# Gate biases moved into ScalarE's tanh, and the start of the kernel put in a new order

## The diff under test

The 16 products of one row that put the gate biases into PSUM go, with their load. The bias, halved on VectorE, is given to ScalarE's tanh, which therefore runs once for each channel tile (the bias is one value for each partition) instead of once for both. The r gate of half 0 gets one PSUM bank for each channel tile, and its decay step runs tile by tile. Two more dummy products stand at the start, two between the first and second set of gate products, three before the tiles of the idle experts. The Gelu table is loaded first, and the exponential of softplus is a power on GpSimd, so ScalarE changes its table one time less before the first tanh. The reciprocal root of the first layer norm's first half is a power on GpSimd instead of ScalarE's root and VectorE's reciprocal. `gated_x(1)` and `step_input(1)` now stand ahead of `first_apply` on VectorE. Many steps behind that are in another order on every engine.

```diff
+            return ring[2][:, c * P:(c + 1) * P] if g else ring[c][:, 0:P]     # gate_out, half 0
 # sync
-            sp.dma_start(bias_row[:], gate_rows).then_inc(gate_rows_loaded.sem, 16)
-            sp.wait_ge(part_zero.sem, part_zero.nth())
 # tensor: gate_products
-                        last = pe.matmul(..., start=False, stop=c == CT - 1 and kt == CT - 1)
-                last.then_inc(signal[h].sem, 1)
+                        last = pe.matmul(..., start=kt == 0, stop=kt == CT - 1)
+                    last.then_inc(signal[h].sem, 1)
 # tensor: order
-            keep_warm(6)
-            gate_biases(0, 0)
-            gate_biases(0, 1)
-            gate_biases(1, 0)
+            keep_warm(8)
             gate_products(0, 0)
+            keep_warm(2)
             gate_products(1, 0)
             gate_products(0, 1)
-            gate_biases(1, 1)
+            turn_x0(0)
             gate_products(1, 1)
             output_biases()
+            keep_warm(3)
             idle(0, 4)
-            turn_x0(0)
             idle(4, 8)
...
+            idle(16, NB1)
             turn_x1_half(0)
             turn_x1_half(1)
-            idle(16, NB1)
             down(0)
 # scalar
+            def gate(h, g, c):
+                act.wait_ge(gate_bias.sem, gate_bias.nth())
+                act.wait_ge(ready[h].sem, ready[h].nth(c if h == 0 and g == 0 else CT - 1))
+                b = g * CT + c
+                act.activation(dst[:, c, at(h)], gate_out(h, g, c), ACT.Tanh, bias=half_b[:, b:b + 1], scale=0.5)
-            exp_table()
-            softplus_exp()
-            attention_decay_tanh()
-            early_gelu_table()
-            gelu_of_b1()
-            gate_table()
-            gate(0, 0)
+            first_gelu_table()
+            gelu_of_b1()
+            attention_decay_tanh()
+            exp_table()
+            gate(0, 0, 0)
+            gate(0, 0, 1)
+            decay_tanh(0)
             decay_exp(0)
-            gate(1, 0)
-            decay_tanh(0)
-            gate(0, 1)
+            gate(1, 0, 0)
+            gate(1, 0, 1)
+            gate(0, 1, 0)
             decay_tanh(1)
+            gate(0, 1, 1)
             decay_exp(1)
-            first_root_table()
+            sqrt_table()
             root(0)
+            root(1)
             bias_copy()
-            root(1)
-            first_root_of(0)
             gelu_table()
-            gate(1, 1)
+            gate(1, 1, 0)
+            gate(1, 1, 1)
 # vector
+            def first_step(c):
+                dve.tensor_scalar(step_s[:, c, at(0)], th_r[:, c, at(0)], 1.0, c4[:, c:c + 1], ALU.add, ALU.mult)
 # softplus
+                dve.tensor_scalar(half_b[:, :], vec[:, V_BA:V_BA + 2 * CT], 0.5, None, ALU.mult)
+                dve.wait_ge(lam_exp.sem, lam_exp.nth())
 # first_mean
+                dve.tensor_scalar(rs[0][:, 0, 0:1], mv[0][:, 0, 1:2], EPS, None, ALU.add)
 # order
-            first_inverse()
+            gated_x(1)
+            step_input(1)
             first_apply(0)
             first_apply(1)
+            scan(1, 0)
             first_copy(0)
             first_copy(1)
-            gated_x(1)
-            step_input(1)
-            scan(1, 0)
             scan(1, 1)
 # gpsimd
+            def lambda_exp():
+                pool.tensor_tensor(ser[:, 1, :], e_base[:, :], ser[:, 0, :], ALU.pow)
             clear()
+            lambda_exp()
+            shared_tenth()
+            rstd(0, 0)
+            clear_gates()
```

More of the change, by code:

```diff
@@ L1 @@
+import math
 import concourse.bass as bass
@@ L25 @@
 ROUTE, R_SHIFT, R_DIFF = 19, 2, 15
-POOL_ONE = 4
+POOL_ONE = 5
 HAD_STEPS = 3
@@ L170, in program @@
         PER = {"scanned": CT, "route": ROUTE, "hid_z": NT, "hid_ready": NT, "out_z": OUTS, "combined": OUTS, "kv_scanned": 2 * CT}
-        PER |= {n: 0 for n in ("ln0_var", "ln0_stats", "y_ready", "y_turned", "x1_ready", "x1_turn", "x1_copied")}
+        PER |= {n: 0 for n in ("ln0_stats", "y_ready", "y_turned", "x1_ready", "x1_turn", "x1_copied")}
+        PER |= {n: CT for n in ("r_z", "i_z", "r_tanh", "i_tanh", "s_ready")}
         PER |= {n: FT for n in ("ff_z", "ff_tanh", "ff_silu", "ff_ready")}
@@ L177, in S2 @@
             return [Signal(name, 1, sem, h * PER.get(name, 1)) for h in range(HALVES)]
-        vec_loaded, cst_loaded, gate_a_loaded, gate_x_loaded, gate_rows_loaded = (
-            S(n, 16) for n in ("vec_loaded", "cst_loaded", "gate_a_loaded", "gate_x_loaded", "gate_rows_loaded"))
+        vec_loaded, cst_loaded, gate_a_loaded, gate_x_loaded = (
+            S(n, 16) for n in ("vec_loaded", "cst_loaded", "gate_a_loaded", "gate_x_loaded"))
+        gate_bias, lam_ready, lam_exp = S("gate_bias"), S("lam_ready"), S("lam_exp")
         bias_z, bias_ready, ones_ready = S("bias_z"), S("bias_ready"), S("ones_ready")
-        first_var, first_root = S("first_var"), S("first_root")
         dense_loaded, w2_loaded, ew2a_loaded, ew2b_loaded, ew1a_loaded, ew1b_loaded, core_loaded, attn_loaded, w1_loaded, w3_loaded = (
@@ L219, in gate_out @@
         def gate_out(h, g, c):
-            return gate_bank[h][g][:, c * P:(c + 1) * P]
+            if h:
+                return (upto, outs[1])[g][:, c * P:(c + 1) * P]
+            return ring[2][:, c * P:(c + 1) * P] if g else ring[c][:, 0:P]
         def piece(q):
@@ L258, in _ @@
         def _(pe):
[L259 to L266, removed]
             def gate_products(h, g):
@@ L276, in gate_products @@
                         col = (c * CT + kt) * P
-                        last = pe.matmul(gate_out(h, g, c), heads[g][:, col:col + P], x[h][:, kt, :], start=False, stop=c == CT - 1 and kt == CT - 1)
-                last.then_inc(signal[h].sem, 1)
+                        last = pe.matmul(gate_out(h, g, c), heads[g][:, col:col + P], x[h][:, kt, :], start=kt == 0, stop=kt == CT - 1)
+                    last.then_inc(signal[h].sem, 1)
             def keep_warm(n):
@@ L288, in output_biases @@
                 pe.wait_ge(b2_loaded.sem, b2_loaded.nth())
-                pe.matmul(bias_out, ones[:], bias_part[:, ROW_BIAS:ROW_COLS], start=True, stop=True).then_inc(bias_z.sem, 1)
+                pe.wait_ge(ones_ready.sem, ones_ready.nth())
+                pe.matmul(bias_out, ones[0:E + 1, :], bias_part[0:E + 1, ROW_BIAS:ROW_COLS], start=True, stop=True).then_inc(bias_z.sem, 1)
             def hadamard(q):
@@ L317, in idle @@
                     pe.wait_ge(cst_loaded.sem, 16)
-                    pe.matmul(idle_out, cst[:, C_ROWS:C_ROWS + P], bias_part[:, 0:L], start=True, stop=False)
+                    pe.wait_ge(r_tanh[0].sem, r_tanh[0].nth(CT - 1))
+                    pe.matmul(idle_out, cst[0:E + 1, C_ROWS:C_ROWS + P], bias_part[0:E + 1, 0:L], start=True, stop=False)
                     pe.wait_ge(b1_ready.sem, b1_ready.nth())
@@ L374, in logits @@
             def logits(h):
-                freed, i = (h_ready[1], 0) if h else (r_tanh[1], 0)
+                freed, i = (h_ready[1], 0) if h else (r_tanh[1], CT - 1)
                 pe.wait_ge(freed.sem, freed.nth(i))
+                pe.wait_ge(dense_loaded.sem, 16)
+                if h:
+                    pe.wait_ge(x1_copied[1].sem, x1_copied[1].nth())
                 for kt in range(CT):
+                    if h == 0:
+                        pe.wait_ge(x1_half_copied.sem, x1_half_copied.nth(kt))
                     last = pe.matmul(logit_bank[h][:, 0:P], x1_t[h][:, kt, :], w[:, ROUTER + kt * E:ROUTER + kt * E + P],
@@ L562, in _ @@
             first(0, 0)
+            turn_y1()
             first(0, 1)
             first(0, 2)
-            turn_y1()
+            second(0, 0)
             first(0, 3)
+            second(0, 1)
             first(0, 4)
-            second(0, 0)
-            second(0, 1)
             first(0, 5)
             second(0, 2)
+            second(0, 3)
             first(0, 6)
+            second(0, 4)
             first(0, 7)
-            second(0, 3)
-            second(0, 4)
             first(0, 8)
+            second(0, 5)
             first(0, 9)
+            second(0, 6)
             first(0, 10)
-            second(0, 5)
-            second(0, 6)
+            second(0, 7)
+            turn_gates(0)
             first(0, 11)
-            second(0, 7)
             first(0, 12)
-            turn_gates(0)
             first(0, 13)
-            first(0, 14)
             to_channels(1, x1_tok, x1_ready, x1_turn)
@@ L589, in _ @@
             second(0, 9)
+            second(0, 11)
+            first(0, 14)
             second(0, 10)
@@ L592, in _ @@
             first(0, 16)
-            second(0, 11)
             second(0, 12)
+            second(0, 13)
             first(0, 17)
-            second(0, 13)
             second(0, 14)
+            down(1)
             second(0, 15)
             first(0, 18)
-            down(1)
+            first(0, 19)
+            first(0, 20)
             second(0, 16)
@@ L603, in _ @@
             second(0, 18)
-            first(0, 19)
-            first(0, 20)
```

(152 more changed lines are left out.)

68 lines of the change are left out of this document (32 added, 36 removed).

## What the kernel has to compute

```python
# layer 0, first sublayer: gated recurrence over the tokens
r = sigmoid(x @ Wa.T + ba);  i = sigmoid(x @ Wx.T + bx)
a = exp(-8 * softplus(-Lam) * r)
u = sqrt(1 - a**2) * (i * x)
h_t = a_t * h_(t-1) + u_t                 # scan over 256 tokens
x1 = layernorm(x + h)
# layer 0, second: h = x1 @ down_w; 8 experts of 128 to 512 hidden channels, gelu, top 2 by a router;
# each expert not chosen still gives gelu(b1) @ w2 + b2; a shared expert; up_w; core_w on gelu(x1)
x2 = layernorm(x1 + moe(x1))
# layer 1, first: linear attention, 16 heads, decaying scans of k and k*v, phi = elu + 1
x3 = layernorm(x2 + attention(x2))
# layer 1, second: gated feed-forward, hidden size 1024, with a Walsh-Hadamard transform of size 1024
# (the kernel applies it to the second weight matrix)
out = layernorm(x3 + ffn(x3))
```

## Baseline

| what | value |
|---|---|
| time, median of 3 runs | 88.33 us (88.22 to 88.71) |
| profiled execution: its time | 88.07 us |
| its span, slowest core (core 1) | 86.3 us |
| spans of cores 0 to 7 | 85.9, 86.3, 82.7, 86.1, 86.0, 82.8, 85.0, 85.3 us |
| granted clock, every core | 1.00 |
| busy on core 1: PE, DVE, ACT, POOL | 92%, 67%, 50%, 14% |
| first tanh of the gates starts, core 1 and core 2 | 10.27 and 7.32 us |

### Its profile

The page is one execution under the profiler, slowest core; times in us unless marked ns, Lnnn a source line. Parts: engine busy times, 40 slices in busy tenths (PEclk is TensorE's granted clock), DMA queues, the critical chain, the costliest instruction groups (busy, mean ns, idle before and its releaser), DMA issues.

```text
span 86.3 us, 1633 instructions; the slowest of 8 cores (82.7 to 86.3 us)
## 1 busy us (share of the span) xinstructions
PE 79.3 (92%) x578; PEld 73.7 (85%) x578; DVE 58.1 (67%) x194; ACT 43.3 (50%) x120; POOL 11.7 (14%) x24
## 2 busy tenths in 40 slices
PE   5759999999999999999999999999999999999910
PEld 5658999999798999898999987999999789999800
DVE  0060047578989999987989799867998724656560
ACT  4288169445687876699850412664331242313610
POOL 7900000003002900002000302110030400000200
PEclk9999999999999999999999999999999999999999
DMA  1889999999999920000000000000000000000011
GB/s 9 208 200 271 297 303 321 307 353 327 308 342 319 311 114 0 8 0 0 0 0 0 0 0 8 0 0 0 4 8 0 0 0 0 0 0 0 0 61 61
DMA packets 2331, 8.93 MB, mean 103 GB/s; under 512 B 394, under 2 KB 659, under 8 KB 1812
## 3 DMA queue, kind: packets, MB, share of 16 engines
q1 hardware_dynamic: 2180, 8.44, 31.8%
q10 hardware_dynamic: 144, 0.39, 1.5%
HBM read 8.57 MB, written 0.26 MB: 102 GB/s over the span
## 4 chain that ended last, share of the span: by engine, by line
PE 74%; DVE 11%; DMA 5%; ACT 3%; issue 2%; POOL 1%; SPq 0%; DVEq 0%
PE bank L523 17%; PE bank L436 9%; PE bank L535 8%; PE bank L277 6%; PE bank L477 6%; DMA gate_bias_row<-in_gate_rows 5%; PE bank L266 4%; PE bank L408 4%; PE bank L298 2%; PE bank L510 2%; PE bank L326 2%; PE bank L454 2%; PE bank L360 2%; PE bank L497 2%; ACT L724 1%
## 5 line engine op out<-in xcount | busy, mean ns | idle before, releaser
L523 PE MATMUL bank<-x_turned,weights_sb 128*128 128x128 f32 x128 | 15.8, 276 | 0.0
L523 PEld LDWEIGHTS bank<-x_turned,weights_sb 128*128 128x128 f32 x128 | 15.3, 192 | 0.3 <-ACT x_turned L720 0.2
L823 ACT ACTIVATE expert_hidden<-bank,vectors_sb 128x128 f32<-128x128 f32 x42 | 12.9, 374 | 3.1 <-PE bank L408 2.7
L408 PE MATMUL bank<-gelu_h,weights_sb 128*128 128x128 f32 x84 | 12.1, 276 | 0.0
L436 PE MATMUL bank<-weights_sb,expert_hidden 128*128 128x128 f32 x80 | 11.9, 277 | 0.0
L408 PEld LDWEIGHTS bank<-gelu_h,weights_sb 128*128 128x128 f32 x84 | 10.8, 192 | 0.3 <-ACT gelu_h L811 0.2
L436 PEld LDWEIGHTS bank<-weights_sb,expert_hidden 128*128 128x128 f32 x80 | 10.4, 191 | 0.3 <-ACT expert_hidden L823 0.2
L851 ACT ACTIVATE expert_hidden<-bank 128x128 f32<-128x128 f32 x16 | 4.4, 277 | 9.7 <-PE bank L523 9.7
L1378 POOL TENSOR_TENSOR ln_rstd<-ln_rstd,neg_half 128x1 f32<-128x1 f32 x6 | 3.7, 615 | 35.8 <-DVE ln_rstd L1020 35.8
L724 ACT ACT_TABLE_LOAD x6 | 7.7, 1283 | 1.2 <-PEq L1475 1.2
L1147 DVE SCALAR_TENSOR_TENSOR expert_hidden<-expert_hidden,bank 128x128 f32<-128x128 f32 x16 | 4.5, 281 | 5.6 <-ACT expert_hidden L851 5.5
(11 more groups left out here) (170 smaller groups left out, 129.3 us busy)
## 6 DMA issues: line engine op xcount, KB each, us to landing
weights_sb<-in_weights SPq DMA_DIRECT2D x4, 1024.0 KB, 19.3
weights_sb<-in_weights SPq DMA_DIRECT2D x2, 768.0 KB, 11.0
weights_sb<-in_weights SPq DMA_DIRECT2D x2, 512.0 KB, 9.6
gate_a_and_x<-in_head_a ACTq DMA_DIRECT2D x1, 384.0 KB, 4.3
gate_x_and_x<-in_head_x SPq DMA_DIRECT2D x1, 384.0 KB, 5.6
weights_sb<-in_weights SPq DMA_DIRECT2D x1, 384.0 KB, 12.6
consts_sb<-in_consts SPq DMA_DIRECT2D x1, 264.0 KB, 6.7
weights_sb<-in_weights SPq DMA_DIRECT2D x1, 264.0 KB, 7.7
```

Source lines behind the costliest of these rows:

```text
L408: pe.matmul(first_bank[n][:, 0:P], w[:, col:col + P], h_gelu[h][:], start=True, stop=True).then_inc(hid_z[h].sem, 1)
L523: last = pe.matmul(in_ring(h, j)[:, g * P:(g + 1) * P], w[:, col:col + P], x3_t[h][:, kt, :], start=kt == 0, stop=kt == CT - 1)
L823: act.activation(hid[h][:, t, :], first_bank[h * NT + t][:, 0:P], ACT.Gelu, bias=b).then_inc(hid_ready[h].sem, 1)
```

## Expected

The prediction took TensorE, busy 22.11 of 22.70 us from `down(0)`, as the bound, so only an earlier start pays: `down(0)` 2.5 us earlier, nothing counted behind it, 88.3 - 2.5 = 85.8 us, range 84.5 to 87.2.

## Timing with the edit

The kernel now needs 3.1% less time.

The changed kernel takes 85.62 us (median of 4 runs, 85.26 to 86.29) against 88.41 us (4 runs, 88.22 to 88.71): a ratio of 0.969, 95% interval 0.9615 to 0.9765. In some executions of any of these kernels cores show a lower mean granted clock (down to 0.83) and run longer; times are taken from the others alone, and in the last two experiments, where every kernel ran so, only the first 23 us are read.

The account below looks back on a forecast made before the run.

Parts of the forecast that it names:

- The change pays only by starting the expert stage earlier.: Expert stage from `down(0)`: TensorE busy 22.11 of 22.70 us, so only starting before 20.71 us on core 1 pays.
- Bringing all cores to the case of core 2, which was fast already, is what counts.: Kernel start: core 2 had full pace, `down(0)` 3.55 us sooner, span 3.6 us shorter; the slowest core sets the time.
- With dummies reaching 4.8 us, full pace soon behind.: Start of TensorE: bias products gone, r products start near 5 us behind their load, full pace expected soon after.
- The first tanh of the gates, then held by ScalarE's table, near 6.6 us.: Gates on ScalarE: the first tanh waits for its table, ready near 6.6 instead of 8.2 us.
- `down(0)` at 18.2 us on core 1.: Start of the expert stage: `down(0)` summed to 18.2 us, 2.5 us earlier than before.
- Given back on the path: about 0.8 us for the split tanh, 0.1 for the power, 0.9 for the steps ahead of `first_apply`.: Before `down(0)`: split tanh some 0.8 us, GpSimd's power 0.6 against 0.5 us, `gated_x(1)` and `step_input(1)` 0.9 us.
- Behind `down(0)` I count nothing.: Expert stage: the new order has under 0.6 us of idle time to win and can lose it; counted as nothing.
- The strongest way to the other side: Late pace on one core leaves about 1 us, VectorE's new expert-stage order holds TensorE 1.7 us: 89.0 us; slower: chance 0.08.

Follow-up runs that it names:

- the last two experiments: Changed kernel with six one-row products added before the r products, and changed kernel with fourteen full dummies instead of eight; no times, `down(0)` at up to 22.47 and 19.02 us.

## Looking back

### Why the kernel got faster, and where the prediction held

The main cause: TensorE is done with the first three sets of its gate products 2.8 to 3.9 us earlier on five of the six slow cores (1.1 us on the sixth), for two reasons. Six one-row bias products (twelve instructions, 2.9 us on the six slow cores) no longer stand ahead of the r products, the first of the gates' products. And TensorE comes to full pace much earlier. Before, six of eight cores ran the r products at half pace (eight instructions in 2.08 us, against 1.06 to 1.16 at full pace) and stayed at it until past 10 us; after, seven of eight are at full pace by about 5.6 us. The expert stage, led in by the product `down(0)`, began at 20.71 us on the slowest core and begins at 17.7 to 18.5 us on seven cores, 19.53 us on the eighth.

How the gain of 2.8 us divides: with the dummies (products of zeros at the start) made of one row, all eight cores ran the r products at half pace, and the kernel took 86.84 us. So about 1.7 us of the gain (from 88.50 us) are there without full pace in the r products, 0.6 us of them behind `down(0)`, and about 1 us comes with full pace (1.2 us by the medians, 86.84 to 85.62; 0.9 by the ratios to the kernel before). What held the pace low was the one-row bias products, together with the dummies ending too soon. With six one-row products put back ahead of the r products, useless ones, four of eight cores stayed at half pace and `down(0)` came at up to 22.47 us; with as many full products all eight cores were at full pace, and it came at 19.02 us at the latest. On a core that had full pace already, nothing was won: core 2 had a span of 82.7 us before and 83.0 after.

- "The change pays only by starting the expert stage earlier." It held for most of the gain. TensorE was busy 22.11 of 22.70 us in that stage of the kernel before. By the slowest spans, 86.3 us fell to 84.5 us in the profiled executions, and 0.6 us of that lie behind `down(0)` (65.6 us became 65.0).
- "Bringing all cores to the case of core 2, which was fast already, is what counts." It held. Core 2 took 82.7 us; the fastest core after takes 82.7 us too. The gain is in the six others.
- "With dummies reaching 4.8 us, full pace soon behind." The outcome held on seven cores, but the reason was only half of it. With eight dummies in the kernel before, one-row products left in, the time did not fall (ratio 1.0034, interval 1.0005 to 1.0063), and five of eight cores stayed at half pace. With six dummies in the changed kernel it took 86.34 us, and with eight of one row 86.84 us, against 85.62 us. So the removal of the one-row products, with the shorter path, is the larger part (88.5 to 86.3 us with six dummies, all other edits in it), and the two dummies more are the smaller one (0.5 to 0.7 us, intervals overlapping). The edits were not tried one by one beyond this.
- "The first tanh of the gates, then held by ScalarE's table, near 6.6 us." It came earlier, at 5.57 us on core 1 and 5.46 to 6.59 us over all cores. That bought little, for a wait was left out: the second set of gate products needs a load of its own, and on the seven cores at full pace it starts when that has landed, at 6.55 to 7.25 us, against 6.77 us on core 2 before. On core 2 the first tanh is 1.56 us earlier (7.32 to 5.76), and the first square root of the gates not at all (11.64 to 11.71 us). That the load is what cancels it is read from that core's timeline; no run moved the load.
- "`down(0)` at 18.2 us on core 1." It was 17.72 there, and 17.72 to 18.45 on the seven cores at full pace. The figure can be had from core 2 (17.16 us, less 0.7 for the tanh, plus 1.8 given back), so it stands for a core at full pace; the core left at half pace, 19.53 us, was not in the sum.
- "Given back on the path: about 0.8 us for the split tanh, 0.1 for the power, 0.9 for the steps ahead of `first_apply`." The direction held, the sizes did not. On core 2, behind the first square root, the power and the two steps `gated_x(1)` and `step_input(1)` cost 0.42 us together and not 1.0: VectorE does these steps while GpSimd works out the power. One term was missing, 0.35 us: the transposes of the scanned state stand behind more instructions of the idle experts' tiles on TensorE. With 0.07 us later at the root, `down(0)` is 0.82 us later there (17.16 to 17.98). The split tanh cannot be told apart from the wait for the load. All this is read from the trace; no run isolates it.
- "Behind `down(0)` I count nothing." This step missed by 0.6 us, on every core. It is not the new order: with the old order back on TensorE, ScalarE and VectorE behind the start, that stretch took 64.6 us instead of 65.0, and the kernel 85.22 us. It comes from the start, most likely from the second half's scan and gates being done earlier against `down(0)`, or from GpSimd's order. On core 1 VectorE's routing began 1.97 us behind it before (22.68 against 20.71 us) and 1.17 us after (18.89 against 17.72 us), and before, TensorE's weight load waited 0.35 us for that routing's gates. This last link is read from the traces, not isolated.

The strongest way to the other side, a core that stays slow plus a stall of VectorE, came half: core 7 stayed slow in the profiled execution, which at 86.29 us is the slowest of four, but no stall followed.

The time of 85.62 us was near the 85.8 us forecast in part by luck, for two misses offset each other: 0.6 us more gained behind `down(0)`, and about 0.3 us less at it (2.8 us in all, less 0.6, against the 2.5 forecast). The mechanism, more cores at full pace early and no bias products ahead of the r products, is what happened.

### What to carry to other kernels

Look at every core's first products before the slowest core's chain: where two cores of eight do the same work in half the time, the others' state is what the metric pays for, and the fast core's span says how much there is to win (3.6 us here, of which 2.8 were won). Warm TensorE with products of full rows up to the first real ones, and leave no long run of one-row products between them; a bias that is one value for each partition can be given to ScalarE's activation instead. More dummies are not free: with fourteen in place of eight the r products started at 5.64 to 6.78 us instead of 4.50 to 5.25, and whether that pays in time was not measured. A start made faster can be spent again on the next load, and on the fillers ordered ahead of the critical step (0.35 us on core 2), so place them anew against it.

### What the runs showed of the hardware

- TensorE's pace in the first 12 us has two levels, 0.26 and 0.13 us for one instruction of 128 columns (2.08 and 1.06 us for eight), a ratio of two like that of the clock's two levels, 1.2 and 2.4 GHz. Where every core starts at half pace the granted clock reads 1.00 all the same, so there the pace must be read from the rows' durations. Where the pace fell back later (core 5 of the kernel before with eight dummies), the granted clock did show it: 0.50 from 9.00 to 10.80 us, with eight instructions in 1.91 us, which is the lower level. The Trainium skill, page "TensorE: Matmul & The Clock Gate", section "Seeing it yourself", warns that such clock events of the trace have been unreliable; this trace agrees for the first stretch (1.00 at 2.08 us for eight) and not for the later fall.
- When the pace rises differs from core to core in one execution of one program. In the kernel before it had risen by the bias products at 4.1 us on two cores and only at 10 to 12 us on the others. The Trainium skill, the same page, section "What's actually happening", says that the number of slow products at a kernel's start varies between runs, and gives 6, 11 and 14; by these rows it varies between cores of one execution too, from about 13 instructions on core 2 (an estimate: its twelve dummies, and one more by the 1.74 us of the twelve one-row instructions, which take 1.60 at full pace and 2.92 at half) to 48 on core 0 of the kernel before.
- Behind sixteen one-row instructions the next eight took 2.08 us on all eight cores. Behind sixteen full ones in the changed kernel, seven cores took 1.10 to 1.57 us and one 2.07 us, that one after a stop of 0.5 us. The stop alone does not decide: core 0 took 1.16 us behind one of 0.69 us; its sixteen instructions had taken 3.64 us, so the pace had risen within them, against 3.78 us on the core that stayed slow. Behind twenty-eight full ones, all eight took 1.05 to 1.06 us. The pace can also fall again behind one-row products: in the kernel before with eight dummies, one core ran eight instructions in 1.16 us and the next two sets of eight in 1.84 and 1.91 us.
